# A two-layer graph attention and max-aggregation kernel: registers loaded for several quads at once, one wait of TensorE per quad, and masks of four heads in one transfer

**Trace summary.** How to read it: one execution, slowest core, us unless ns; L and a number is a source line. 1 busy time by engine, 2 the same in 40 slices (tenths; PEclk the granted TensorE clock), 3 DMA queues, 4 the chain that set the end, 5 groups by cost and what they waited for, 6 DMA issues and landing times.

```text
span 7262.0 us, 135760 instructions
## 1 busy us (share of the span) xinstructions
PE 4762.5 (66%) x24383; PEld 4460.9 (61%) x24383; DVE 4788.5 (66%) x15204; ACT 4638.8 (64%) x10637; POOL 4892.4 (67%) x5170
## 2 busy tenths in 40 slices
PE   6777777777776677777777777764455555555556
PEld 6776677676676577667767667753444444444445
DVE  4666666666666746666666666676666666666667
ACT  5766666766676576666766667765555555555558
POOL 5676666766666476676666676734777777777772
PEclk6555555555555755555555555566888888888889
DMA  8444444444443353444444444426666666666664
GB/s 225 108 107 108 110 109 109 110 106 108 110 111 91 90 145 104 108 111 110 108 107 106 108 110 110 111 71 189 162 169 169 176 165 176 164 175 166 171 168 135
DMA packets 820580, 943.33 MB, mean 130 GB/s; under 512 B 185720, under 2 KB 549570, under 8 KB 819522
## 3 DMA queue, kind: packets, MB, share of 16 engines
q1 hardware_dynamic: 658962, 595.34, 29.5%
q0 software_dynamic: 160256, 335.36, 19.9%
q10 hardware_dynamic: 432, 2.45, 0.1%
HBM read 883.19 MB, written 49.44 MB: 128 GB/s over the span
## 4 chain that ended last, share of the span: by engine, by line
DVE 27%; PE 23%; POOL 21%; issue 16%; ACT 7%; DVEq 3%; DMA 2%; SPq 0%; ACTq 0%; POOLq 0%
POOL G L661 21%; PE bA L759 10%; DVE ch L1400 8%; DVE acc L1380 8%; PE bS L794 7%; ACT st L1021 3%; PE bE L794 2%; PE bM L794 2%; DVE acc L1375 2%; ACT S L1035 2%; ACT st L1025 1%; DVEq L1380 1%; DVEq L1246 1%; DVE kx L1439 1%; DVE ch L1433 1%
## 5 line engine op out<-in xcount | busy, mean ns | idle before, releaser
L661 POOL DMA_INDIRECT G<-table,idx x3328 | 3146.8, 946 | 1399.8 <-issue 952.8
L759 PEld LDWEIGHTS bA<-adst,st 128*128 128x128 f32 x7872 | 1689.5, 318 | 1041.5 <-issue 1039.5
L759 PE MATMUL bA<-adst,st 128*128 x7872 | 1658.8, 337 | 973.2 <-ACT st L1025 947.4
L794 PE MATMUL bS<-G,S 128*128 x8816 | 1853.3, 368 | 300.1 <-DVE acc L1380 284.4
L661 POOL DMA_INDIRECT G<-ztable,idx x1664 | 1570.1, 944 | 524.3 <-issue 502.9
L1035 ACT ACTIVATE S<-iota_row,nd 128x128 f32<-128x128 f32 x5904 | 1864.3, 387 | 75.8 <-issue 66.1
L794 PEld LDWEIGHTS bS<-G,S 128*128 128x128 f32 x8816 | 1624.2, 263 | 386.5 <-issue 378.5
L1380 DVE TENSOR_TENSOR acc<-acc,bS 128x136 f32 (+1 forms) x4408 | 1279.1, 290 | 523.8 <-DVE acc L1380 82.5
L1039 ACT ACTIVATE S<-S,one_col 128x512 f32<-128x512 f32 x1476 | 1065.1, 722 | 47.9
L1045 ACT ACTIVATE bP<-ch 128x128 f32<-128x128 f32 x104 | 29.3, 282 | 1324.7 <-DVE ch L1444 1324.7
L1025 ACT ACTIVATE st<-st,one_col 128x512 f32<-128x512 f32 x984 | 710.0, 722 | 31.9
(11 more groups left out here) (216 smaller groups left out, 4052.7 us busy)
## 6 DMA issues: line engine op xcount, KB each, us to landing
xr<-d_drel SPq DMA_DIRECT2D x984, 256.0 KB
xr<-in_ew SPq DMA_DIRECT2D x312, 256.0 KB
st<-d_neg SPq DMA_DIRECT2D x312, 256.0 KB
G<-table,idx POOLq DMA_INDIRECT x3328
G<-ztable,idx POOLq DMA_INDIRECT x1664
isend<-in_ew SPq DMA_DIRECT2D x104, 256.0 KB
isend<-d_neg SPq DMA_DIRECT2D x104, 256.0 KB
table<-G SPq DMA_DIRECT2D x48, 264.0 KB, 4.3
```

What stands on the lines that cost most here:

```text
L661: pool.indirect_dma_start(G[:, r, c, 0:width], None, from_table, bass.IndirectOffsetOnAxis(ap=idx[:, r, c:c + 1], axis=0)).then_inc(gather ...
L759: mm = pe.matmul(bA[:, bass.ds(chunks[s], HEADS)], st[:, i % 3, s, :], adf[:, bass.ds(tiles[s], HEADS)], start=False, stop=True, skip_grou ...
L794: mm = pe.matmul(bank_of(l, u, r, k)[:, j * w:(j + 1) * w], S[:, onehots(r, i), s, :], Gf[:, bass.ds(chunk_at[0][s], w)], start=True, stop ...
```

**Timings so far.**

| | before |
|---|---|
| time, median of 3 runs | 7266.08 us (7264.44 to 7268.27) |
| the profiled execution: own time | 7263.85 us |
| the profiled execution: span | 7262.0 us |
| PE busy | 4762.5 us (66%) |
| DVE busy | 4788.5 us (66%) |
| ACT busy | 4638.8 us (64%) |
| POOL busy | 4892.4 us (67%) |
| chain that ended last, by engine | DVE 27%, PE 23%, POOL 21%, issue 16%, ACT 7%, DVEq 3%, DMA 2% |

**Computes.**

```python
def gat_conv(x, src, dst, W, att_src, att_dst, bias):      # twice
    h = (x @ W).reshape(N, HEADS, HEAD_DIM)
    e = a_src[src] + a_dst[dst]                            # a_* = sum(h * att_*)
    e = jnp.where(e > 0, e, NEG_SLOPE * e)
    e_max = segment_max(e, dst)
    ex = jnp.exp(e - e_max[dst])
    alpha = ex / (segment_sum(ex, dst)[dst] + 1e-16)
    return segment_sum(h[src] * alpha[:, :, None], dst) + bias

x = layernorm(x + relu(gat(relu(gat(x)))))
msgs = z[dst] @ Wd + z[src] @ Ws + edge_weight[:, None] * ww + bm
agg  = segment_max(msgs, dst)                              # 0 where a node has no edge
out  = layernorm(x + relu(z @ W1a + agg @ W1b + b1) @ W2 + b2)
```

**Patch.** One register load now serves several quads. In the attention layers TensorE and VectorE load the selection registers of quads 0 to 3 at once (16 registers) and those of quads 4 to 8 at once (20); in the last layer it is quads 0 to 5 (24) and 6 to 8 (12). `expand_quad` loads its four tile and four chunk registers in one load instead of two, for which the register values of a unit are laid out quad by quad, with two transfers instead of one. In the attention layers TensorE waits for the accumulator once per quad instead of once per pair: before the first pair it waited until quad i-3 was done and before the second until the third step of quad i-2; now it waits for that third step before the first pair. The mask table in DRAM holds the rows once for each head, so a batch's masks come in one transfer of 128 rows instead of four of 32; the table is written once, by 16 transfers instead of one.

```diff
@@ setup
-        d_neg = dram("d_neg", [NCH, P + 1])
+        d_neg = dram("d_neg", [NB, HEADS, CB, P + 1])
-        regs_exp = sb("regs_exp", [1, RING, 2, US], I32)
+        regs_exp = sb("regs_exp", [1, RING, UQ, 2, QS], I32)
+        def quads_loaded(l, u, i):
+            new = 4 if l < 2 else 6
+            return (0, new) if i < new else (new, quads_of(u))
@@ sync_program
-                    sp.dma_start(d_neg.rearrange("(k q) f -> q k f", q=P), neg).then_inc(neg_out, 16)
+                    neg_to = d_neg.rearrange("(k n) h c f -> n h c k f", n=P // CB)
+                    for n in range(P // CB):
+                        for h in range(HEADS):
+                            sp.dma_start(neg_to[n, h], neg[n * CB:(n + 1) * CB]).then_inc(neg_out, 16)
@@ mask_load
-                rows = d_neg[bass.ds(b * CB, CB), :]
-                for h in range(HEADS):
-                    sp.dma_start(nm[h * CB:(h + 1) * CB, r % 3, :], rows).then_inc(mask_in[r], 16)
+                rows = d_neg.rearrange("b h c f -> (b h c) f")[bass.ds(b * P, P), :]
+                sp.dma_start(nm[:, r % 3, :], rows).then_inc(mask_in[r], 16)
@@ exp_load
-                sp.dma_start(regs_exp[:, r, :, 0:n], d_tbl[2:4, bass.ds(u * US, n)].rearrange("(a k) n -> a k n", a=1)).then_inc(exp_in[r], 16)
+                rows = d_tbl[2:4, bass.ds(u * US, n)].rearrange("k (q s) -> k q s", s=QS)
+                for k in range(2):
+                    sp.dma_start(regs_exp[:, r, 0:quads_of(u), k], rows[k:k + 1]).then_inc(exp_in[r], 16)
@@ step_load: the mask rows of the last layer
-                    rows = d_neg[bass.ds(n * SC, SC), 0:P].unsqueeze(0).to_broadcast([P, SC, P])
+                    rows = d_neg.rearrange("b h c f -> (b h c) f")[bass.ds(b * P + st_ * SC, SC), 0:P].unsqueeze(0).to_broadcast([P, SC, P])
@@ expand_quad
-                tiles = registers(regs_exp[0:1, r, 0, i * QS:(i + 1) * QS], (NT - 1) * 2 * HEADS)
-                chunks = registers(regs_exp[0:1, r, 1, i * QS:(i + 1) * QS], (RING * CB - 1) * HEADS)
+                slots = registers(regs_exp[0:1, r, i].rearrange("a k s -> a (k s)"), max((NT - 1) * 2, RING * CB - 1) * HEADS)
+                tiles, chunks = slots[0:QS], slots[QS:2 * QS]
@@ select_pair (TensorE)
-                    chunk_at[0] = registers(regs_sel[0:1, r, 0, i * QS:(i + 1) * QS], (RING * CB - 1) * RW)
+                    first, last = quads_loaded(l, u, i)
+                    if i == first:
+                        held[0] = registers(regs_sel[0:1, r, 0, first * QS:last * QS], (RING * CB - 1) * RW)
+                    chunk_at[0] = held[0][(i - first) * QS:(i - first + 1) * QS]
...
-                    free = acc_done(l, u, i - 2, 0 if k % 2 == 0 else ops - 2)
-                    if isinstance(u, int) and u == 0 and k < 5:
+                    free = acc_done(l, u, i - 2, ops - 2) if k % 2 == 0 else 0
+                    if isinstance(u, int) and u == 0 and k < 3:
@@ select_quad (VectorE)
-                tiles = registers(regs_sel[0:1, r, 1, i * QS:(i + 1) * QS], (NT - 1) * AW)
+                first, last = quads_loaded(l, u, i)
+                if i == first:
+                    held[0] = registers(regs_sel[0:1, r, 1, first * QS:last * QS], (NT - 1) * AW)
+                tiles = held[0][(i - first) * QS:(i - first + 1) * QS]
```

More of the change, by code:

```diff
@@ L430, in gat_loads @@
                 if l == 0:
-                    sp.wait_ge(neg_out, 16)
+                    sp.wait_ge(neg_out, 16 * (P // CB) * HEADS)
                     sp.wait_ge(goes_out, 32)
@@ L752, in expand_quad @@
                 if i == 0:
-                    pe.wait_ge(exp_in[r], 16 * unit_landed(l, r, it))
+                    pe.wait_ge(exp_in[r], 32 * unit_landed(l, r, it))
                     pe.nop(nofuse=True)
-                tiles = registers(regs_exp[0:1, r, 0, i * QS:(i + 1) * QS], (NT - 1) * 2 * HEADS)
-                chunks = registers(regs_exp[0:1, r, 1, i * QS:(i + 1) * QS], (RING * CB - 1) * HEADS)
+                slots = registers(regs_exp[0:1, r, i].rearrange("a k s -> a (k s)"), max((NT - 1) * 2, RING * CB - 1) * HEADS)
+                tiles, chunks = slots[0:QS], slots[QS:2 * QS]
                 pe.wait_ge(st_made, quad(l, u, i) + 1)
@@ L763, in tensor_program @@
             chunk_at = [None]
+            held = [None]
             def select_pair(l, u, r, it, k):
@@ L1335, in vector_program @@
                 vec.tensor_scalar(Sf[n % 3], bS[(2 + n) % 3][:, :], -1.0, None, ALU.mult).then_inc(tp_used, 1)
-            dve.wait_ge(neg_out, 16)
+            dve.wait_ge(neg_out, 16 * (P // CB) * HEADS)
             dve.wait_ge(goes_out, 32)
@@ L1415, in local_max @@
                 def local_max(b, r, it):
-                    dve.wait_ge(mask_in[r], 80 * landed(l, r, it))
+                    dve.wait_ge(mask_in[r], 32 * landed(l, r, it))
                     marked(b)
```

**After the run.** The edit cost 0.69% of the run time.

| | before | after |
|---|---|---|
| median | 7265.63 us (7262.20 to 7269.66, 8 runs) | 7315.64 us (7314.13 to 7318.17, 8 runs) |
| ratio | | 1.0069, 95% interval 1.0058 to 1.0080 |
| profiled execution: own time, span | 7263.85, 7262.0 us | 7317.39, 7315.6 us |
| instructions in the trace | 135,760 | 131,464 |
| PE, DVE, ACT, POOL busy | 4762.5, 4788.5, 4638.8, 4892.4 us | 4984.8, 4780.0, 4637.5, 4893.8 us |

The account below looks back on a forecast made before the run. GpSimd was taken to bound the last layer, an alternating chain of VectorE, ScalarE and TensorE the attention layers. From 7266 us, minus 42 us for VectorE's loads plus 4 us of setup gave 7228 us, range 7175 to 7272 us.

Parts of the forecast that it names:

- TensorE's register loads are hidden behind queued matmuls, so I give them nothing: TensorE's burst in the attention layers: matmuls follow without a gap, so register loads and waits are hidden; no gain.
- Quads 5 and 6 give 0.4 us per batch, with half a quad's share from quad 8: VectorE, attention layers: loads behind short instructions show, 0.19 us per quad, quad 8 perhaps half; 0.4 us per batch.
- The load of 20 takes 0.75 us and just fits under the transposes: VectorE's quad 4: load scaled from 0.15 us for four registers to 0.75 us, just hidden under sixteen transposes.
- 42 us were forecast: VectorE's saving in the attention layers: 0.4 us per batch over 104 batches, 42 us.
- The setup pays 4 us: Setup, once: 15 more mask transfers cost 6.6 us ahead of the last table stores, first two mask loads return 2.6 us.
- The mask transfers of a batch and the single wait give nothing: Attention layers: no wait of the chain ends on mask transfers, and TensorE's waits are hidden; nothing gained.
- the last layer doesn't move: Last layer: GpSimd runs 1641 gathers end to end in 2050 us, untouched by the diff; no change.
- GpSimd has about 6 us of slack in a batch: Attention layers: gathers at 46 us per batch of 32 leave GpSimd about 6 us, so it doesn't set the pace.
- The rival that I named for a slower kernel: VectorE's load of 20 unhidden, 0.75 us against 0.4 us saved per batch: 7306 us; slower by over 0.2% given 0.14.

**Why the prediction was wrong.**

The main cause of the measured 50 us is TensorE's load of 16 selection registers at once, ahead of quad 0 of each attention batch. TensorE's batched loads alone, on the kernel before, cost 44.8 us; taken out of the changed kernel they gave back 48 us; with all of them kept and only the load of 16 issued earlier, ahead of the fourth to sixth expansion, 47 us came back. The second cause is the mask table, 21 us with its part alone undone, 19 us of them in the setup. Against these, VectorE's batched loads alone made the kernel 22.5 us faster. These three sum to 43 us of 50. The 7 us that are left are within the intervals of the three measurements and were not taken apart further.

**"TensorE's register loads are hidden behind queued matmuls, so I give them nothing": this is the step that failed.** It was true of the loads of four registers, 0.33 us each, and I carried it over to a load of 16, which I had not sized. It took 1.10 us. In the program it stands behind the matmuls of an expansion for which TensorE has waited on ScalarE, idle for 1.2 us. In the mean it began 0.76 us after that expansion started and ended 1.87 us after. The eight matmuls that hide it last 1.86 us, and address arithmetic still stood between the load and quad 0 (0.33 us). The load of four ended 1.08 us after the start of the expansion, and the arithmetic was hidden too. The space between two weight loads ahead of quad 0 went from 0.21 us to 0.75 us in the mean of the attention batches, 0.54 us more, of which 0.43 us per batch arrived at the next batch's logits. Over 104 batches that is 45 us, the measured size (an estimate from 100 of the batches). A stream without gaps shows that the present loads fit, not how much longer a load may become.

**"Quads 5 and 6 give 0.4 us per batch, with half a quad's share from quad 8": the mechanism was right, the size too small, and the share of quad 8 did not show.** The terms, 0.19 us twice and half of that, add to 0.48 us, where I wrote 0.4. The two stretches became 0.38 us shorter each. Quad 8 stands behind the exponents, from which ScalarE goes on by itself; with VectorE's loads alone the stretch from there to the next logits changed by 0.03 us.

**"The load of 20 takes 0.75 us and just fits under the transposes": wrong in size.** It took 1.35 us. I had taken 0.15 us for four registers from the chain of waits, but there a piece ends where the next one takes over; the loads' own durations are 0.34 us. The scaling in proportion would have been too high by a quarter (0.34 us times five is 1.7 us); the base was too low by more than half. Quad 4 began 0.6 us later, which took back most of what quads 5 and 6 gave. Net, VectorE's part is 0.15 us shorter up to the exponents, and with these loads alone the kernel took 7241.13 us against 7263.63 us, 22.5 us faster where 42 us were forecast. The Trainium skill, "Advanced Engine Details and Errata", section "Engine Queue Depths", gives VectorE a queue of eight entries. The traces show fewer than eight over the load: it began with four of the sixteen transposes still to start, in each of the 102 batches that have a quad 4 there, before and after. So only about a microsecond of queued work lay over it (1.06 us in the batch shown), however many transposes stood ahead of it in the program.

**"The setup pays 4 us": right in kind, too small by 17 us.** I had priced 15 more transfers by the 0.44 us that a mask load takes to issue (1.76 us for four). The 16 stores took 20.6 us, 1.29 us each, in SyncE's queue, where the single store of before took 0.69 us, and the last eight table stores waited behind them. I had also overlooked the bytes: 16 stores of 209.6 KB are 3.35 MB where one store of 838.5 KB had carried 0.84 MB. The DMA engines were full at 183 GB/s meanwhile, so the extra 2.5 MB alone are worth about 14 us, an estimate from these two numbers. Even in the kernel before, table stores took 0.38 us each to issue ahead of the mask store, and the first four behind it 0.9 to 3.1 us each. So part of the 1.29 us may be waiting for full DMA engines and not the price of issuing such a store; no run separates the two. The first attention batch started 19 us later, and with the mask part undone the kernel took 21 us less.

**"The mask transfers of a batch and the single wait give nothing", "the last layer doesn't move": right within what the runs resolve.** The mean batch took 43.58 us with one transfer and 43.52 us with four, with TensorE's two waits put back the kernel took 7314.33 us, and the time from the last attention batch to the end was 2461 us before and 2462 us after.

**"GpSimd has about 6 us of slack in a batch": the conclusion held, the number did not.** The 46 us per batch came from a stretch of 1500 us that also holds some 150 us of the passage to the second layer, without gathers of the batches. By the starts of the logits a batch took 43.31 us, and 32 gathers at 1.25 us each are 40 us, so the slack was 3 us. It still sufficed for VectorE's loads alone, which brought the batch to 43.09 us.

The rival that I named for a slower kernel, VectorE's load of 20 in the open, gave 7306 us. That is near the measured 7315.64 us by luck: VectorE's loads made the kernel faster, and the time was lost on TensorE and in the setup.

The Trainium skill, "DMA: Bandwidth & Descriptors", section "Latency and other measured facts", puts the floor of a register load (`tensor_load`) at about 600 ns and says that the compiler unrolls four of them by default to amortize it. By that figure one load for five quads would have saved four floors, 2.4 us, an estimate from that page. The loads of this kernel, which read a tile in on-chip memory, took 0.33 us for four registers and 1.36 us for twenty on TensorE, so the measurement decides: four fifths of the price of a small load go with the number of registers, and there is little to amortize.

**What to carry to other kernels.**

Before merging small loads into one long one, read from the trace whether the price goes by the instruction or by the register; when it goes by the register, merging moves the cost rather than removes it. Then look at the place where the merged load stands: it belongs ahead of a wait that the engine has anyway, with more queued work over it than it and the address arithmetic behind it last. Price a transfer's issue by a row of the same kind (a store at the same point of the program, not a load), count the bytes that a new layout adds, and ask what stands behind it in its queue. Apply such a change engine by engine: here VectorE's half alone gave 7241.13 us, the fastest kernel of all that ran.

**What the runs showed of the hardware that I had not expected.**

- A register load on TensorE and VectorE took 0.33 to 0.34 us for 4 registers, 0.59 us for 8 (TensorE), 0.85 us for 12, 1.10 us for 16, 1.35 to 1.36 us for 20 and 1.60 to 1.62 us for 24 (12 and 24 in the last layer), almost a straight line with 0.065 us per register.
- 16 stores of 32 partitions each, with the rows of 516 bytes scattered over the table, held the issuing queue for 1.29 us each (0.51 us the first, 0.86 to 2.19 us the others) while the DMA engines were full; one store of all 128 partitions took 0.69 us.
- The granted clock of the attention stretch, a mean over its two levels, was 0.58 of full speed before, 0.56 after, and 0.57 with TensorE's loads put back quad by quad; but that last kernel, with TensorE busy for 1115 us of 1500 us, ran as fast as the kernel before with 1070 us. With TensorE's second wait put back in the changed kernel it was busy for 1062 us at 0.57, and the kernel took as long as with 1114 us at 0.56. More busy time at a lower clock does not by itself mean a longer path.
